# Two-layer graph network: who rounds and splits the operands of the first two graphs, and in which order the weights are loaded

## The edit

Graph 0's x is rounded by VectorE for block 0 alone; blocks 1 to 3 are ScalarE's, each behind the rounding of the adjacency block of the same number. The three weight loads (w0, wk, wq) are issued ahead of graph 1's x. The high part of w0 is made by VectorE, behind the last low part of graph 0's adjacency. Graph 1's x is rounded behind ScalarE's split of t of graph 0, and its low part is made by GpSimd behind w0's; the low part of block 3 of graph 1's adjacency moves from VectorE to GpSimd too. TensorE's order of passes changes in block 0 (x's low part ahead of the adjacency's), and in block 3, where each half of t now waits for x's low part only before its third pass. Three new semaphores are left out here.

```diff
@@ -359,22 +361,34 @@
             def make_first_t():
 
                 for k in range(BLOCKS):
-                    ahead = k < BLOCKS - 1
-                    pe.wait_ge(x0h_out, k + 1)
                     pe.wait_ge(adjh_out, k + 1)
-                    if ahead:
+                    if k == 0:
+                        pe.wait_ge(x00h_out, 1)
                         for f in range(CHUNKS):
                             add_to_t(0, f, k, (0,))
-                    pe.wait_ge(adj0l_out, k + 1)
-                    if ahead:
+                        pe.wait_ge(x0l_out, k + 1)
+                        for f in range(CHUNKS):
+                            add_to_t(0, f, k, (2,))
+                        pe.wait_ge(adj0l_out, k + 1)
                         for f in range(CHUNKS):
                             add_to_t(0, f, k, (1,))
-                    pe.wait_ge(x0l_out, k + 1)
-                    for f in range(CHUNKS):
-                        if ahead:
+                    elif k < BLOCKS - 1:
+                        pe.wait_ge(x0h_out, k)
+                        for f in range(CHUNKS):
+                            add_to_t(0, f, k, (0,))
+                        pe.wait_ge(adj0l_out, k + 1)
+                        for f in range(CHUNKS):
+                            add_to_t(0, f, k, (1,))
+                        pe.wait_ge(x0l_out, k + 1)
+                        for f in range(CHUNKS):
                             add_to_t(0, f, k, (2,))
-                        else:
-                            add_to_t(0, f, k).then_inc(t_mm, 1)
+                    else:
+                        pe.wait_ge(x0h_out, k)
+                        pe.wait_ge(adj0l_out, k + 1)
+                        for f in range(CHUNKS):
+                            add_to_t(0, f, k, (0, 1))
+                            pe.wait_ge(x0l_out, k + 1)
+                            add_to_t(0, f, k, (2,)).then_inc(t_mm, 1)
 
             def make_t(m, f):
                 if f == 0:
@@ -389,7 +403,10 @@
                     if f == 0:
                         reach(pe, adjh_out, m, 4, k + 1)
                         if m == 1:
-                            pe.wait_ge(adj1l_out, k + 1)
+                            if k < BLOCKS - 1:
+                                pe.wait_ge(adj1l_out, k + 1)
+                            else:
+                                pe.wait_ge(adj13l_out, 1)
                         else:
                             reach(pe, adjl_out, m - 2, 4, k + 1)
                     last = add_to_t(m, f, k)
@@ -556,6 +573,9 @@
 
             for k in range(BLOCKS):
                 split_adj(0, k)
+                if k:
+                    act.wait_ge(x0_in[k], 16)
+                    nc.scalar.activation(x_h[:, k, :], xin[:, 0, k, :], ACT.Copy).then_inc(x0h_out, 1)
 
             def normalise(m, pair):
                 reach(act, shift2_out, m, 2, pair + 1)
@@ -574,20 +594,16 @@
 
             def turn(m):
                 now, after, later = exists(m), exists(m + 1), exists(m + 2)
-                if is_first(m + 2):
-                    split_x(m + 3)
-                    act.wait_ge(w0_in, 16)
-                    nc.scalar.activation(flat(w0_h), flat(w0_f), ACT.Copy).then_inc(w0h_out, 1)
                 if after:
                     split_t(m + 1, 1)
                 if is_first(m + 1):
+                    split_x(m + 2)
                     for k in range(BLOCKS):
                         split_adj(m + 2, k)
                     act.wait_ge(fold_mm, 1)
                     nc.scalar.activation(wqk_h[:, :, :], psum[:, FOLD_BANK[0]:FOLD_BANK[0] + 2, 0:FEATURES],
                                          ACT.Copy).then_inc(wqkh_out, 1)
-                    for k in range(BLOCKS):
-                        act.wait_ge(x0_in[k], 16)
+                    act.wait_ge(x0_in[0], 16)
                     sum_x(m + 1)
                     act.wait_ge(wv_in, 16)
                     nc.scalar.activation(wv_h[:, :, 0:FEATURES], wv_f[:, :, :], ACT.Copy).then_inc(wvh_out, 1)
@@ -779,19 +795,18 @@
                         nc.vector.tensor_scalar(yout[:, (m - 1) % 2, q, :], sums(m - 1)[:, q, :], mv2[:, q, 0:1],
                                                 rstd2[:, q:q + 1], ALU.subtract, ALU.mult).then_inc(norm_out_dve, 1)
                 if is_first(m + 2):
+                    dve.wait_ge(x0_in[0], 16)
+                    nc.vector.tensor_copy(x_h[:, 0], xin[:, 0, 0]).then_inc(x00h_out, 1)
                     for k in range(BLOCKS):
-                        dve.wait_ge(x0_in[k], 16)
-                        nc.vector.tensor_copy(x_h[:, k], xin[:, 0, k]).then_inc(x0h_out, 1)
                         dve.wait_ge(adjh_out, k + 1)
                         nc.vector.tensor_tensor(adj_l[:, k, :], adj[:, 0, k, :], as32(adj_h[:, k, :]),
                                                 ALU.subtract).then_inc(adj0l_out, 1)
-                    reach(dve, xh_out, m + 3, 1, 0)
-                    nc.vector.tensor_tensor(x_parts(m + 3)[1], xin[:, 1], as32(x_parts(m + 3)[0]),
-                                            ALU.subtract).then_inc(x1l_out, 1)
+                    dve.wait_ge(w0_in, 16)
+                    nc.vector.tensor_copy(w0_h[:, :, :], w0_f[:, :, :]).then_inc(w0h_out, 1)
                 if after:
                     split_t(m + 1, 1)
                 if is_first(m + 1):
-                    for k in range(BLOCKS):
+                    for k in range(BLOCKS - 1):
                         reach(dve, adjh_out, m + 2, 4, k + 1)
                         nc.vector.tensor_tensor(adj_l[:, k, :], adj[:, 1, k, :], as32(adj_h[:, k, :]),
                                                 ALU.subtract).then_inc(adj1l_out, 1)
@@ -936,10 +951,18 @@
                                         ALU.pow).then_inc(rstd1_out, 1)
 
             for k in range(BLOCKS):
-                pool.wait_ge(x0h_out, k + 1)
+                if k == 0:
+                    pool.wait_ge(x00h_out, 1)
+                else:
+                    pool.wait_ge(x0h_out, k)
                 nc.gpsimd.tensor_tensor(x_l[:, k], xin[:, 0, k], as32(x_h[:, k]), ALU.subtract).then_inc(x0l_out, 1)
             pool.wait_ge(w0h_out, 1)
             nc.gpsimd.tensor_tensor(flat(w0_l), flat(w0_f), as32(flat(w0_h)), ALU.subtract).then_inc(w0l_out, 1)
+            reach(pool, xh_out, 1, 1, 0)
+            nc.gpsimd.tensor_tensor(x_parts(1)[1], xin[:, 1], as32(x_parts(1)[0]), ALU.subtract).then_inc(x1l_out, 1)
+            reach(pool, adjh_out, 1, 4, BLOCKS)
+            nc.gpsimd.tensor_tensor(adj_l[:, BLOCKS - 1, :], adj[:, 1, BLOCKS - 1, :], as32(adj_h[:, BLOCKS - 1, :]),
+                                    ALU.subtract).then_inc(adj13l_out, 1)
             pool.wait_ge(const_set, 1)
 
             def turn(m):
```

More of the change, by code:

```diff
@@ L118, in build @@
         wvc_out, wvh_out, wvl_out = sem("wvc_out"), sem("wvh_out"), sem("wvl_out")
-        x0h_out, x0l_out = sem("x0h_out"), sem("x0l_out")
+        x00h_out, x0h_out, x0l_out = sem("x00h_out"), sem("x0h_out"), sem("x0l_out")
         xh_out, xl_out = sem("xh_out"), sem("xl_out")
         adjh_out, adjl_out = sem("adjh_out"), sem("adjl_out")
-        adj0l_out, adj1l_out, x1l_out = sem("adj0l_out"), sem("adj1l_out"), sem("x1l_out")
+        adj0l_out, adj1l_out, adj13l_out, x1l_out = (sem(n) for n in ("adj0l_out", "adj1l_out", "adj13l_out", "x1l_out"))
         wvch_out = sem("wvch_out")
@@ L215, in _ @@
             sp.wait_ge(adj_in[0][0], 16)
-            load_x(1)
             for tile, dram, loaded in ((w0_f, w0, w0_in), (wk_f, wk, wk_in), (wq_f, wq_bq, wq_in)):
                 sp.dma_start(tile[:, :, :].rearrange("p k f -> p (k f)"), dram).then_inc(loaded, 16)
+            load_x(1)
             for k in range(BLOCKS):
```

## The computation

```python
def reference(x, adj, W0, Wq, bq, Wk, bk, Wv, bv):
    # layer 0, for each graph
    t = einsum('bnm,bmf->bnf', adj, x)
    o = relu(einsum('bnf,fd->bnd', t, W0))
    o = o * (sum(x != 0, axis=-1, keepdims=True) > 0)
    x1 = layernorm(x + o)
    # layer 1
    q, k, v = x1 @ Wq.T + bq, x1 @ Wk.T + bk, x1 @ Wv.T + bv
    w = adj * exp(einsum('bqd,bkd->bqk', q, k))
    w = w / sum(w, axis=2, keepdims=True)
    return layernorm(x1 + einsum('bqk,bkd->bqd', w, v))
```

## The kernel as it stood

| | |
|---|---|
| time, median of 3 runs | 434.96 us (434.64 to 435.17) |
| profiled execution, its own time | 435.54 us |
| its span | 433.5 us |
| busy: PE / DVE / ACT / POOL | 98% / 81% / 65% / 45% of the span |
| mean granted TensorE clock | 0.997 of full speed |
| chain of work that ended last, PE's share | 92% |
| first matmul of o of graph 0 / of t of graph 1 / first transpose | 15.14 / 18.04 / 23.54 us |

### One profiled run, no edit

One profiled execution on the slowest core, in us unless ns is written; L12 is line 12 of the kernel. 1 busy time (PEld: TensorE's weight loads), 2 busy tenths in 40 slices (PEclk: granted clock), 3 DMA queues, 4 the chain that ended last, 5 costly groups with the idle time before them and its releaser, 6 DMA issues.

```text
span 433.5 us, 7570 instructions
## 1 busy us (share of the span) xinstructions
PE 424.8 (98%) x2688; PEld 384.3 (89%) x2688; DVE 349.3 (81%) x932; ACT 280.0 (65%) x569; POOL 193.4 (45%) x160
## 2 busy tenths in 40 slices
PE   7999999999999999999999999999999999999994
PEld 6889899898998989899898988989899898988994
DVE  4868698796978969698796978969698796968796
ACT  3685675767757586675767757586675767753763
POOL 2363364624536264354625536264354625532031
PEclk9999999999999999999999999999999999999998
DMA  7803105023060420505023060410505023010102
GB/s 260 281 31 100 47 2 191 5 62 133 0 197 2 109 86 18 177 0 189 8 64 132 0 196 0 126 72 23 174 0 183 12 65 131 2 50 0 51 0 98
DMA packets 15733, 35.49 MB, mean 82 GB/s; under 512 B 1744, under 2 KB 3024, under 8 KB 15696
## 3 DMA queue, kind: packets, MB, share of 16 engines
q1 hardware_dynamic: 15120, 34.48, 24.5%
q10 hardware_dynamic: 576, 0.52, 0.4%
HBM read 26.61 MB, written 8.39 MB: 81 GB/s over the span
## 4 chain that ended last, share of the span: by engine, by line
PE 92%; DVE 3%; DMA 1%; issue 1%; ACT 1%; POOL 1%; POOLq 0%; SPq 0%; DVEq 0%; ACTq 0%
PE psum L428 20%; PE psum L355 19%; PE psum L331 19%; PE psum L317 10%; PE psum L412 10%; PE psum L282 7%; PE psum L286 3%; PE psum L459 3%; DMA adj<-in_adj_t 1%; DVE wgt L843 0%; DVE wgt_l L835 0%; DVE adj_l L786 0%; PE psum L263 0%; DVE y_l L803 0%; ACT wgt_h L620 0%
## 5 line engine op out<-in xcount | busy, mean ns | idle before, releaser
L914 POOL TENSOR_TENSOR adj_l<-adj,adj_h 128x512 fp32r<-128x512 f32 x56 | 72.0, 1298 | 117.8 <-ACT adj_h L543 117.8
L428 PE MATMUL psum<-v_l,wgt_h 128*128 128x258 f32 x240 | 67.7, 282 | 0.0
L428 PE MATMUL psum<-v_h,wgt_l 128*128 128x258 f32 x240 | 67.7, 282 | 0.0
L428 PE MATMUL psum<-v_h,wgt_h 128*128 128x258 f32 x240 | 67.6, 282 | 0.0
L953 POOL TENSOR_TENSOR x1b<-x,bv 128x1024 f32<-128x1024 f32 x16 | 38.2, 2386 | 52.4 <-DVE u L692 51.2
L679 DVE TENSOR_TENSOR t_l<-psum,t_h 128x512 fp32r<-128x512 f32 x32 | 22.1, 691 | 43.8 <-ACT t_h L547 43.8
L637 ACT ACTIVATE wgt<-psum,c_key 128x512 f32<-128x512 f32 x60 | 40.9, 682 | 21.6 <-PE psum L331 21.4
L615 ACT ACTIVATE wgt_h<-wgt 128x512 fp32r<-128x512 f32 x60 | 37.7, 628 | 16.1 <-DVE wgt L855 16.1
L355 PE MATMUL psum<-adj_h,x_h 128*128 128x512 f32 x120 | 47.7, 402 | 0.3 <-POOL x_l L940 0.3
L355 PE MATMUL psum<-adj_l,x_h 128*128 128x512 f32 x120 | 46.6, 392 | 0.8 <-DVE adj_l L786 0.8
L331 PE MATMUL psum<-x1t_l,y_h 128*128 128x512 f32 x120 | 46.9, 391 | 0.0
(11 more groups left out here) (118 smaller groups left out, 1190.2 us busy)
## 6 DMA issues: line engine op xcount, KB each, us to landing
adj<-in_adj_t SPq DMA_DIRECT2D x64, 256.0 KB, 5.4
xin<-in_x SPq DMA_DIRECT2D x15, 512.0 KB, 5.9
out<-yout SPq DMA_DIRECT2D x15, 512.0 KB, 3.0
xin<-in_x ACTq DMA_DIRECT2D x4, 128.0 KB, 6.5
wq_f<-in_wq_bq SPq DMA_DIRECT2D x1, 258.0 KB, 6.0
w_f<-in_w SPq DMA_DIRECT2D x1, 256.0 KB, 5.7
wk_f<-in_wk SPq DMA_DIRECT2D x1, 256.0 KB, 5.9
wv_f<-in_wv_t SPq DMA_DIRECT2D x1, 256.0 KB, 6.2
```

What stands on the lines that cost most here:

```text
L428: last = nc.tensor.matmul(psum[:, Q_BANK[q], 0:VCOLS], st[:, k, q * P:(q + 1) * P], mv[:, k, :], start=(k == 0 and n == 0), stop=(k == BLO ...
L914: nc.gpsimd.tensor_tensor(adj_l[:, k, :], adj[:, m % RING, k, :], as32(adj_h[:, k, :]), ALU.subtract).then_inc(adjl_out, 1)
```

## On the chip

The kernel needs nearly the same time, 0.32% more.

| | median, us | runs | ratio to the kernel before, 95% interval |
|---|---|---|---|
| before | 434.94 (434.57 to 435.30) | 9 | |
| after | 436.34 (435.98 to 436.63) | 9 | 1.0032 (1.0022 to 1.0043) |

The change made the kernel 1.40 us slower. The profiled execution of the kernel after took 436.41 us with a span of 434.5 us, near its median. That of the kernel before took 435.54 us, 0.60 us over its median, so positions in its head lie late: a later run whose code is the same up to t of graph 0 has that point at 13.14 instead of 13.64 us, 0.5 us earlier.

A forecast was written before the change was run, and what follows sets the result against it. TensorE waits for split operands in the first 26 us and is nearly always busy after, so a shift of the head's end counts in full: 434.96 + 1.5 = 436.5 us, range 435.0 to 437.4.

The forecast's parts named there:

- GpSimd and VectorE exclude each other for a whole operation: In the head, a VectorE operation with two SBUF inputs and a GpSimd one do not run side by side: exclusive lock.
- VectorE is free of the adjacency differences 2.45 us later: Graph 1's adjacency differences: GpSimd's 128x1024 difference holds VectorE off until about 17.0 us; VectorE's last ends at 19.85, 2.45 later.
- The early gain is 0.45 us: Graph 0's x: last difference stays near 11.9 us; only two of six following products, 0.23 us each, run ahead: minus 0.45.
- The early gain is swallowed: At the x1 transposes, late x1 from VectorE costs plus 1.5 us, with the small first gain already lost in it.
- The sum, plus 1.5 us: Second half of transposes: last x1 at about 25.5 us, TensorE there near 24.0; 434.96 + 1.5 = 436.5 us.
- The strongest way to a faster kernel: Head: differences interleave without blocking, last x difference early, x1 on time: about 434.0 us; chance of over 0.2% faster 0.12.

## Review

### Why the prediction was right

Forecast 436.5 us, measured 436.34. The main cause of the loss is the one that was named: GpSimd's differences of graph 1's x (128x1024) and of block 3 of its adjacency (128x512) shut VectorE out of its own differences of two SBUF inputs, and VectorE, late with these, is late with graph 0's residual sum and x1, which TensorE's transposes wait for. With both put back on VectorE, and all else of the change kept, the kernel took 434.78 us, 1.56 us less than after the change. With a spare GpSimd difference added to that, whose result nobody reads, it took 436.73 us. How much the exclusion costs hangs on when GpSimd begins: with GpSimd's two differences alone put into the kernel before, where graph 1's x is rounded early, the loss was 0.44 us (435.44 against 435.00).

Point by point:

- *GpSimd and VectorE exclude each other for a whole operation.* Right. In the kernel after, VectorE's 0.68 us difference took 2.48 us, and ended 0.55 us behind GpSimd's. The Trainium skill, "SBUF — State Buffer", "Who interferes with whom", says that a VectorE instruction with two SBUF inputs contends with a GpSimd instruction that reads SBUF, and that whoever comes first holds the pair for the whole instruction; the trace agrees.
- *VectorE is free of the adjacency differences 2.45 us later.* Right. The two profiled executions show 19.27 against 17.40 us, 1.87 us; but that of the kernel before was late, with t of graph 0 done at 13.64 us where a run with the same code up to there had it at 13.14. Against an execution at its median the lag is about 2.4 us (an estimate, 1.87 + 0.50). GpSimd began graph 1's x at 14.01 us, where the forecast, in positions of the late execution, had 14.5; the turns taken behind it came as foreseen.
- *The early gain is 0.45 us, as the differences still alternate and graph 0's last one stays near 11.9 us.* This term was mis-sized. In the kernel after it ended at 10.98 us, and TensorE waited for none of its last products. In the run with GpSimd's two differences alone, whose code up to here is that of before and whose adjacency blocks were rounded within about 0.2 us of the same times, t of graph 0 was done at 13.14 us; with the change but both differences on VectorE at 12.20 us: 0.94 us. What had been missed is that with the roundings on ScalarE the last high part no longer stands in VectorE's line: in these two runs VectorE had it at 10.18 us and ScalarE at 9.72. Which of the moved roundings, TensorE's order and the loads gave how much was not run apart. The prediction also took 11.9 us from a profiled execution that was itself 0.6 us over its median and whose blocks 1 and 3 were rounded 0.5 us later.
- *The early gain is swallowed.* Right. TensorE came to o and t of graph 1 earlier, and then stood in front of operands that VectorE made: 11.03 us busy of the 12 from 12 to 24 us, against 11.97 before.
- *The sum, plus 1.5 us.* The forecast set the last x1, 25.5 us, against the 24.0 us at which TensorE had reached its second half of transposes. The last x1 ended at 24.88 us, 0.6 us earlier than forecast, and 24.0 was itself about 0.6 us later than in an execution at its median: both positions were built on the late profiled execution. The two errors cancel in the difference. With the early gain mis-sized as well, it is in part luck that the total came within 0.2 us.
- *The strongest way to a faster kernel, without the exclusion: 434.0 us.* It did not come about. With the exclusion taken out of graph 1's stage by putting both differences back, the kernel stood at 434.78 us, ratio 0.9995 (0.9986 to 1.0004), no difference from before that these runs resolve. Most of the rest of the 0.94 us is held back by graph 1's x: rounded behind the t splits, its difference of 1.22 us comes right ahead of the adjacency differences on VectorE. With that difference left out the kernel took 434.17 us and TensorE entered the transposes without a wait, but inside them it still stood 0.40 us (0.23 and 0.17) in front of x1. That an earlier rounding with the difference made would keep this gain was not tried.

### What to carry to other kernels

Moving an elementwise operation from VectorE to an idle GpSimd can take nothing off VectorE where both read two SBUF inputs at that time: VectorE gave away 1.8 us of work here and was done 1.8 us later. Before such a move, look at what VectorE does while GpSimd would run. Differences that read PSUM and one SBUF tile ran beside it: with GpSimd's two differences alone put into the kernel before, VectorE's two t differences began at 13.12 us together with GpSimd's and took 1.38 us; in the kernel after, where GpSimd stood idle for most of that time, they took 1.37 us. Differences of two SBUF tiles took turns with it. And follow the late engine to what stands behind it in its own order: TensorE's direct waits for the late differences came to 0.9 us (0.19 and 0.75), but what set the end was x1, further on in VectorE's order, for which the transposes waited: its last part ended at 24.88 us and they at 25.49.

### What the runs showed of the hardware

The two engines take turns even when VectorE's operations stand back to back. In the run with the spare operation, GpSimd, issued at 15.32 us, was done at 18.09, and three of VectorE's four differences took 0.68 us each while one took 2.88: it got in behind one that was running, ahead of the next. So in these runs the number of turns, and not only the work, set when VectorE was done: block 3's difference, which on GpSimd ended 1.14 us behind VectorE's first, cost the kernel 0.67 us there (436.34 against 435.67 us), although it took 0.6 us of work off VectorE.

Putting the weight loads ahead of graph 1's x showed no effect on when graph 0's adjacency blocks could be rounded: blocks 1 and 3 began at 6.78 and 8.82 us in one execution with the old order and at 7.29 and 9.36 us in another, and at 6.70 and 8.78 us with the new. No run changed the loads alone.
